# Batch 0's norms and routing placed inside the mixer's last steps; batch 1's rows and evictions shared by two engines

### What does this kernel compute?

```python
x = x + _layernorm(mixer(_layernorm(x)))        # state recurrence over L
h = _layernorm(x)
gate_logits = einsum('bsd,de->bse', h, Wg)      # 12 experts
topw, sel = top_k(gate_logits, 3); topw = softmax(topw)
y[e] = gelu(h @ Wup[e] + bup[e]) @ Wdown[e] + bdown[e]
x = x + _layernorm(sum_e cw[e] * y[e])
...                                             # linear recurrent layer, then a routed attention block
```

### What does the change do?

Batch 0's steps of the two norms are drawn to steps 20 to 25, and its statistics of the mixer result go into earlier steps. `LATE` puts its transposes, logits and ranks after steps 25 to 29. The routing that stood in one loop over the batches is now the functions `choose`, `members` and `places`, with the same operations, called for batch 0 in steps 27 to 30. Three of batch 0's scatters are issued ahead of the gating of the last group. For batch 1, VectorE takes half of the normalised rows and half of the evictions of the transposes, half of the statistics move to steps 25 and 29 or between additions, and the weights of the choice are computed after the list of experts. Batch 0's routing uses buffers of the expert pipeline.

```diff
@@ -202,6 +197,14 @@
...
+        NEC = E * BT
+        early = [b[:, i * NEC:(i + 1) * NEC] for b in HB + WUB[:1] for i in range(2)]
+        oh = [early[0:TOPK], [route(NEC) for _ in range(TOPK)]]
+        MK = [early[3], route(NEC)]
+        PI = [early[4], route(NEC)]
+        PO = [early[5], route(NEC)]
+        over_ = [early[6], route(NEC)]
+        RK = WUB[1][:, 0:2 * NEC]
...
@@ -421,8 +429,8 @@
         GATE = [[(1, 0)], [(1, 1)], [(1, 2)], []]
 
 
-        LATE = {31: [("T", 0), ("T", 1), ("T", 2), ("T", 3), ("logits", 0)]}
-        BLOCKS = GROUPS * 5 + BG + 1
+        LATE = {25: [("T", 0), ("T", 1)], 26: [("T", 2), ("T", 3)], 27: [("logits", 0)], 29: [("ranks", 0)]}
+        BLOCKS = GROUPS * 5 + BG + 2
...
 
+            def scatter(h, tiles):
+
+                for t in tiles:
+                    for k in range(TOPK):
+                        c = k * TILES + t
+                        pool.indirect_dma_start(slots_x, bass.IndirectOffsetOnAxis(posu[:, c:c + 1], 0),
+                                                NX[:, t * D:(t + 1) * D], None).then_inc(s_sx[h], 16)
+
             decayed_c(0)
             for k in range(TILES):
                 g, c = divmod(k, GT)
                 if k + 1 < TILES:
                     decayed_c(k + 1)
+                else:
+                    pool.wait_ge(s_zf, 16 * ZERO)
+                    pool.wait_ge(s_xn[1][0], BG)
+                    pool.wait_ge(s_pos, 1)
+                    scatter(0, range(AHEAD_OF_LAST))
                 if c == GT - 1:
                     gated(g)
 
-                if k in (26, 27):
-                    for r in (2 * (k - 26), 2 * (k - 26) + 1):
+                if k == 22:
+                    for r in range(BG):
                         pool.wait_ge(s_res[0][0], r + 1)
                         x = slice(r * GW, (r + 1) * GW)
                         pool.tensor_tensor(X[:, x], X[:, x], A[:, x], ALU.add).then_inc(s_X[0][0], 1)
             pool.wait_ge(s_CE, TILES)
 
-            pool.wait_ge(s_zf, 16 * ZERO)
-            for h in range(2):
-                pool.wait_ge(s_xn[1][h], BG)
-                pool.wait_ge(s_pos, h + 1)
-                for t in range(h * BT, (h + 1) * BT):
-                    for k in range(TOPK):
-                        c = k * TILES + t
-                        pool.indirect_dma_start(slots_x, bass.IndirectOffsetOnAxis(posu[:, c:c + 1], 0),
-                                                NX[:, t * D:(t + 1) * D], None).then_inc(s_sx[h], 16)
+            scatter(0, range(AHEAD_OF_LAST, BT))
+            pool.wait_ge(s_xn[1][1], HALF)
+            pool.wait_ge(s_xnd, BG - HALF)
+            pool.wait_ge(s_pos, 2)
+            scatter(1, range(BT, TILES))
...
@@ -740,6 +757,9 @@
                     v.wait_ge(s_res[0][b], g + 1)
                     x = slice((b * BG + g) * GW, (b * BG + g + 1) * GW)
                     v.tensor_tensor(X[:, x], X[:, x], A[:, x], ALU.add).then_inc(s_X[0][b], 1)
+                    if g >= 1:
+                        group_stats(X, b, g - 1, s_X[0][b])
+                group_stats(X, b, BG - 1, s_X[0][b])
 
             def add_to_x(e, b):
...
+            def choose(h):
...
+            def members(h):
...
+            def places(h, part):
...
+            def half_row(k):
 
                 if k == 20:
                     ask_for_r(0)
-                    group_stats(A, 0, 0)
-                    group_stats(A, 0, 1)
+                    group_stats(A, 0, 3)
                 elif k == 21:
-                    group_stats(A, 0, 2)
-                    group_stats(A, 0, 3)
-                elif k == 22:
-                    result_moments(0)
-                elif k == 24:
                     result_scale(0)
-                elif k == 27:
-                    group_stats(X, 0, 0, s_X[0][0])
-                    group_stats(X, 0, 1, s_X[0][0])
-                elif k == 28:
+                elif k == 23:
                     group_stats(X, 0, 2, s_X[0][0])
                     group_stats(X, 0, 3, s_X[0][0])
                     ask_for_root(0)
+                elif k == 24:
+                    finish_norm(0)
+
+            def first_row(k):
+
+                if k in (9, 13, 17, 25, 29):
+                    g = (k - 5) // GT
+                    b, g = (0, g - 1) if g <= 3 else (1, g - 5)
+                    v.wait_ge(s_oev, (b * BG + g + 1) * GT)
+                    group_stats(A, b, g)
+                if k == 20:
+                    result_moments(0)
+                elif k == 22:
+                    group_stats(X, 0, 0, s_X[0][0])
+                    group_stats(X, 0, 1, s_X[0][0])
+                elif k == 27:
+                    choose(0)
+                elif k == 28:
+                    members(0)
+                elif k == 29:
+                    places(0, 0)
                 elif k == 30:
-                    finish_norm(0)
+                    places(0, 1)
 
             v.memset(ST[0], 0.0).then_inc(s_upd, 1)
             decays(0)
@@ -920,6 +1099,7 @@
                     front(k + 1)
                 for gj in carried(CONV, g, c):
                     conv(*gj)
+                half_row(k)
                 back(k)
                 if k % PAIR == 1 and k // PAIR + 2 < TILES // PAIR:
                     decays(k // PAIR + 2)
...
+            v.wait_ge(s_oev, TILES)
+            ask_for_r(1)
+            group_stats(A, 1, 2)
+            group_stats(A, 1, 3)
+            result_moments(1)
+            result_scale(1)
+            add_result(1)
+            ask_for_root(1)
+            finish_norm(1)
+            v.wait_ge(s_cf, noff[0])
+            for g in range(HALF, BG):
+                for t in range((BG + g) * GT, (BG + g + 1) * GT):
+                    i = v.tensor_scalar(NX[:, t * D:(t + 1) * D], X[:, t * D:(t + 1) * D], RS[:, t:t + 1], NB[:, t:t + 1],
+                                        ALU.mult, ALU.add)
+                i.then_inc(s_xnd, 1)
             step(v.tensor_scalar(etf[:, :], iotaJ[:, :], total[:, 0:1], -1.0, ALU.subtract, ALU.max))
             settle()
             step(v.tensor_scalar(etf[:, :], etf[:, :], 1.0, float(E), ALU.add, ALU.min))
+            count_starts(0)
+            for g in range(HALF, BG):
+                k = BG + g
+                v.wait_ge(s_tr[1][1], g + 1)
+                v.tensor_copy(T[:, k * GW:(k + 1) * GW], PB[k % 2][:, :]).then_inc(s_Td, 1)
+            choose(1)
+            members(1)
+            places(1, 0)
+            places(1, 1)
+            count_starts(1)
             step(v.tensor_scalar(etc[:, FULL:ST_], etc[:, FULL:ST_], float(E), None, ALU.add))
...
@@ -1076,6 +1150,8 @@
             step(v.tensor_tensor(etf[:, :], etf[:, :], etc[:, :], ALU.add))
             settle()
             v.tensor_copy(eti[:, :], etf[:, :]).then_inc(s_et, 1)
+            weights(0)
+            weights(1)
             v.wait_ge(s_bias, 32)
             v.wait_ge(s_wup, 16 * 8)
             v.wait_ge(s_et, 1)
...
@@ -1456,6 +1532,8 @@
                 src = IN[n % 2][:, :]
                 if g == "T":
                     act.activation(T[:, j * GW:(j + 1) * GW], src, ACT.Copy).then_inc(s_ev, 1)
+                elif g == "ranks":
+                    act.activation(RK, src[:, 0:2 * NEC], ACT.Copy).then_inc(s_ev, 1)
                 elif g == "logits":
                     act.activation(LG[:, 0:E * BT], src[:, 0:E * BT], ACT.Copy).then_inc(s_ev, 1)
                 elif j < 3:
@@ -1511,22 +1589,29 @@
             def first_row(k):
 
                 h = slice(0, BT)
+                if k == 20:
+                    sqrt(SD[:, h], ssq[:, h])
+                elif k == 21:
+                    sqrt(SD[:, h], VR[:, h])
+                elif k == 22:
+                    for g in (2, 3):
+                        normalise(A, A, g, s_res[0][0])
+                elif k == 25:
+                    for g in (2, 3):
+                        normalise(NX, X, g, s_xn[1][0])
+
+            def last_row(k):
+
+                h = slice(0, BT)
                 if k == 21:
-                    sqrt(SD[:, h], ssq[:, h])
-                elif k == 23:
-                    sqrt(SD[:, h], VR[:, h])
-                elif k == 25:
                     coefficients()
                     for g in (0, 1):
                         normalise(A, A, g, s_res[0][0])
-                elif k == 26:
-                    for g in (2, 3):
-                        normalise(A, A, g, s_res[0][0])
-                elif k == 29:
+                elif k == 23:
                     sqrt(SD[:, h], VR[:, h])
-                elif k == 31:
+                elif k == 24:
                     coefficients()
-                    for g in range(BG):
+                    for g in (0, 1):
                         normalise(NX, X, g, s_xn[1][0])
 
             for k in range(TILES):
@@ -1542,6 +1627,7 @@
                     evict_out(g - 1, c)
                 for gj in carried(FILL, g, c) + LATE.get(k, []):
                     evict_in(*gj)
```

(222 more changed lines are left out.)

4 lines of the change are left out of this document (3 added, 1 removed).

### What did one profiled run look like?

The page is one execution under the profiler, slowest core; times in us unless marked ns, Lnnn a source line. Parts: engine busy times, 40 slices in busy tenths (PEclk is TensorE's granted clock), DMA queues, the critical chain, the costliest instruction groups (busy, mean ns, idle before and its releaser), DMA issues.

```text
span 802.1 us, 13727 instructions
## 1 busy us (share of the span) xinstructions
PE 483.5 (60%) x3100; PEld 395.4 (49%) x3101; DVE 477.8 (60%) x1504; ACT 371.1 (46%) x923; POOL 254.1 (32%) x282
## 2 busy tenths in 40 slices
PE   1847999988776050699999988888620022200252
PEld 1724566655556040599999988877310011100142
DVE  4038877798615626244444466666596975888351
ACT  4544566669462340355555554458740039330122
POOL 2001222324310777777100077600487500000000
PEclk9996799999675555699999999999955557555575
DMA  9621212322025111333222244321112301030000
GB/s 308 265 61 34 65 44 54 64 50 43 14 103 212 43 53 49 102 118 115 82 65 64 70 111 110 106 58 35 40 36 53 95 0 39 13 98 8 4 1 4
DMA packets 65721, 57.96 MB, mean 72 GB/s; under 512 B 8452, under 2 KB 52580, under 8 KB 65668
## 3 DMA queue, kind: packets, MB, share of 16 engines
q1 hardware_dynamic: 43876, 37.54, 15.9%
q0 software_dynamic: 6240, 12.73, 5.4%
q10 hardware_dynamic: 15552, 7.08, 3.1%
HBM read 30.46 MB, written 24.74 MB: 69 GB/s over the span
## 4 chain that ended last, share of the span: by engine, by line
PE 41%; DVE 18%; issue 14%; POOL 13%; ACT 7%; DMA 3%; ACTq 1%; SPq 0%; DVEq 0%; POOLq 0%
PE PB L1884 10%; PE PB L1871 10%; POOL F L646 7%; POOL slots_x L635 6%; PE PB L1738 4%; ACT A L1404 3%; DVE st L693 2%; PE PB L1793 2%; DVE F L819 2%; PE PB L1715 2%; PE PB L1791 2%; PE PB L1770 2%; PE PB L1758 1%; PE PB L1754 1%; PE PB L1780 1%
## 5 line engine op out<-in xcount | busy, mean ns | idle before, releaser
L1579 ACT ACTIVATE HB<-PB,bup 128x128 f32<-128x128 f32 x432 | 123.0, 370 | 96.2 <-PE PB L1871 62.4
L646 POOL DMA_INDIRECT F<-slots_y,posu x96 | 99.9, 1040 | 151.5 <-DMA slots_y<-YT 122.9
L1871 PE MATMUL PB<-XGT,WUB 128*128 128x128 f32 x864 | 118.1, 281 | 15.1 <-DVE WUB L1093 14.7
L1884 PE MATMUL PB<-F,HB 128*128 x864 | 120.0, 282 | 0.6 <-DVE YT L1103 0.5
L1871 PEld LDWEIGHTS PB<-XGT,WUB 128*128 128x128 f32 x864 | 106.5, 194 | 19.7 <-DVE WUB L1093 18.4
L635 POOL DMA_INDIRECT slots_x<-A,posu x96 | 94.7, 987 | 52.0 <-issue 29.0
L1884 PEld LDWEIGHTS PB<-F,HB 128*128 128x128 f32 x864 | 104.7, 191 | 4.0 <-issue 2.6
L1093 DVE COPY WUB<-F 128x512 f32 x108 | 47.4, 439 | 61.6 <-PE PB L1871 38.3
L1706 PE MATMUL PB<-ident,A 128*128 128x128 f32 x80 | 18.4, 384 | 107.0 <-ACT A L1404 107.0
L1706 PEld LDWEIGHTS PB<-ident,A 128*128 128x128 f32 x80 | 13.1, 197 | 112.1 <-ACT A L1404 97.3
L819 DVE SCALAR_TENSOR_TENSOR F<-F,WM 128x512 f32<-128x512 f32 x72 | 60.8, 847 | 1.7
(11 more groups left out here) (322 smaller groups left out, 959.9 us busy)
## 6 DMA issues: line engine op xcount, KB each, us to landing
slots_x<-zt SPq DMA_DIRECT2D x3, 2304.0 KB, 18.7
XG<-slots_x SPq DMA_DIRECT2D x108, 64.0 KB
slots_y<-YT ACTq DMA_DIRECT2D x108, 64.0 KB
F<-dec_rows SPq DMA_DIRECT2D x16, 258.0 KB, 3.1
F<-wup SPq DMA_DIRECT2D x4, 768.0 KB, 9.0
F<-wdown SPq DMA_DIRECT2D x4, 768.0 KB, 10.5
F<-dec_rows SPq DMA_DIRECT2D x32, 64.5 KB, 3.3
X<-u SPq DMA_DIRECT2D x8, 256.0 KB, 5.1
```

What stands on the lines that cost most here:

```text
L646: pool.indirect_dma_start(RG[:, (t * TOPK + k) * D:(t * TOPK + k + 1) * D], None, slots_y[0:made * P, :], bass.IndirectOffsetOnAxis(posu[: ...
L1579: m = act.activation(HB[i % 3][:, c * P:(c + 1) * P], PB[2 + i % 3][:, c * P:(c + 1) * P], ACT.Gelu, bias=bup[:, bass.ds(e * HC + c, 1)])
L1871: m = pe.matmul(PB[2 + i % 3][:, c * P:(c + 1) * P], WUB[i % 2][:, c * P:(c + 1) * P], XGT[i % 2][:, :], start=True, stop=True)
L1884: m = pe.matmul(b, HB[i % 3][:, c * P:(c + 1) * P], WD[:, bass.ds(e * HID + c * D, D)], start=(c == 0), stop=(c == HC - 1))
```

### How long did it take before?

| | before |
|---|---|
| median of 3 runs | 803.70 us |
| profiled execution, its own time | 803.79 us |
| its span in the trace | 802.1 us |
| TensorE busy, matmuls | 483.5 us (60%) |
| VectorE busy | 477.8 us (60%) |
| ScalarE busy | 371.1 us (46%) |
| GpSimd busy | 254.1 us (32%) |
| scatters to the slots, line 635 | 96 of 987 ns, 94.7 us busy |
| mean granted clock of TensorE | 0.782 of full speed |

### Did it help?

The changed kernel took 801.18 us (median of 20 runs, 794.38 to 810.58) against 808.34 us for the kernel before in the same session (20 runs, 800.75 to 815.86). The profiled execution has a span of 796.8 us.

A forecast was written before the change was run, and what follows sets the result against it. Batch 0's 48 serial GpSimd scatters were taken as the bound: block end near 306.5 instead of 323.4 us, 17 us, taken as 19 with a higher clock. From 803.70 this gave 784.5 us, range 776 to 797.

The forecast's parts named there:

- batch 0's 48 serial scatters on GpSimd gate the expert tiles: Before the first expert tile: it cannot load until 48 scatters are issued, one serial GpSimd block, 262.10 to 323.66 us.
- batch 1's routing would be hidden: Batch 1's routing beside batch 0's scatters: expert list near 301 us, before the block ends, so it stays hidden.
- its sharing worth nothing: Batch 1's shared rows and evictions: routing some 7 us shorter, but that gain stays hidden too.
- The estimate of when it ends: Batch 1's routing: starting near 254.5 us, it ends near 296, the expert list near 301.
- So I let the logits, four transposed groups and ranks lengthen the mixer by about 11 us, and waits between logits, choice and ranks by another 4: Mixer steps 20 to 30: with these costs step 31 ends near 246.5 us, where it ended near 231.6.
- what I priced at nothing: Batch 0's norms, put into mixer steps 20 to 30: the forecast names no lengthening of the mixer for them.
- Three scatters have gone ahead: GpSimd at the mixer's end, until about 249 us: three scatters already issued, 45 remain, 45 x 1.28 = 57.6 us.
- I had the block end at 306.5: Batch 0's scatter block on GpSimd: ends near 306.5 us instead of 323.4, 17 us sooner.
- A higher clock in the fuller steps could add some microseconds: TensorE's granted clock in the mixer's fuller steps: a rise adds some microseconds of gain; 17 us was taken as 19.
- ScalarE, already full, delays the evictions of each step: Mixer steps, strongest way to not be faster: with VectorE blocking and weight-load collisions, block starts near 260, time about 801 us.
- The weight loads: At the first scatters, part of the strongest way to not be faster: weight loads collide with them; no separate size.

### Why was the prediction wrong?

The main cause of the small gain: the work put into the mixer's loop was mostly not hidden. Between the state updates of steps 19 and 31 the loop grew from 66.7 to 88.4 us, so of the 29.3 us that had stood between the last update and batch 0's places, and were to be hidden in the loop, 21.7 came back inside it, 13.7 of them already with the norms alone drawn forward. The places were ready 8.0 us sooner, the first expert matmul started 6.8 us sooner (322.57 against 329.37), and the kernel took 0.9928 of its time, some 6 us less, not 19.

- That batch 0's 48 serial scatters on GpSimd gate the expert tiles was right. The last of them was issued at 317.04 instead of 323.66, and the time moved with it.
- That batch 1's routing would be hidden and its sharing worth nothing was right within what the runs can tell. With batch 1's part alone the kernel took 1.0004 of the time before (0.9959 to 1.0048), though its places came 8.7 us sooner after batch 0's. The estimate of when it ends (places near 296, list near 301) was 12 and 11 us early: the chain took 40.0 us as forecast, but began at 268.34 instead of 254.5. The expert list, begun at 312.04, was ready only about 5 us ahead of the issue of the last scatter.
- The step that failed first was "So I let the logits, four transposed groups and ranks lengthen the mixer by about 11 us, and waits between logits, choice and ranks by another 4". It left out the norms, although it had read that ScalarE was full (9.76 of 10 us) just where they were to go; 3.2 of these 9.76 us were eight of the norm rows themselves. With batch 1's part and the norms drawn into steps 20 to 25, but nothing else of batch 0, the loop grew by 13.7 us (17.7 against batch 1's part alone) and the time stood at 1.0050 (0.9994 to 1.0107), no gain. Transposes and logits added 5.3 us and routing 2.7 (differences between single traces, which scatter by some 4 us): what I priced at 15 cost about 8, and what I priced at nothing cost 13.7.
- The second failure was "Three scatters have gone ahead". VectorE finishes the places just ahead of the last update, and with the longer loop both came at 253 us. No scatter was hidden: all 48, and the 2.49 us of gating that had been done at 239 before, lie behind 254.15. I had the block end at 306.5 (the sum, 249 and 57.6, gives 306.6) instead of 323.4 (the trace has 323.66), and the last update at 246.5; the chain left the block at 317.04, 10.5 us later, of which 6.6 are the loop (253.1 against 246.5) and 3.8 the three scatters at 1.28 us each.
- "A higher clock in the fuller steps could add some microseconds" went the other way. The granted clock of the stretch was 0.71 instead of 0.82.
- "ScalarE, already full, delays the evictions of each step" was named as the strongest way to fail, with a block that starts near 260 and a time of 801. That ScalarE holds TensorE up came true in part, as the waits below show, but the block started at 254.15. The weight loads did not hold up the first scatters, which start 1.26 to 1.31 us apart from 260.51 to 276.99, while 331 GB/s were moved (slice 13 of the changed kernel's page, 259 to 279 us). That the median is 801.18 is luck: the kernel before took 808.34 us in the same session, and 0.9928 of the 803.70 that the forecast started from is 797.9.

The norms did not bring much new work into the loop. The kernel before had 21 of batch 0's 32 row activations there too: eight at 196.29, eight at 200.36, and five of the last sixteen.

```profile
196.29 3.18 ACT L1404 ACTIVATE A<-A,NB,RS 128x128 f32<-128x128 f32 x8
200.36 3.19 ACT L1404 ACTIVATE A<-A,NB,RS 128x128 f32<-128x128 f32 x8
...
229.86 1.59 ACT A L1404 x5
231.68 4.33 ACT A L1404 x11
```

With the norms alone drawn earlier ScalarE is busy 46.56 us in the loop instead of 42.80. What changed is where the rows stand. Before, TensorE's waits on ScalarE, added up over the loop from its timeline, were 1.2 us, the longest this one:

```profile
193.27 0.41 PE L1754 MATMUL PB<-ident,F 128*128 128x128 f32 x2 [0.69 <-ACT F L1490]
```

and its longest wait, 2.43 us beside the eight rows of 200.36, was for VectorE. With the norms drawn earlier the waits on ScalarE are 7 to 8 us (7.3 in the changed kernel, 8.1 with the norms alone). The longest of the changed kernel is 3.06 us. ScalarE takes eight rows and then a table load before the Silu and the next rows:

```profile
182.37 3.17 ACT L1480 ACTIVATE A<-A,NB,RS 128x128 f32<-128x128 f32 x8
185.44 0.35 ACT L1568 COPY F<-PB 128x256 f32<-128x256 f32 x1
185.81 1.28 ACT L1561 ACT_TABLE_LOAD   x1
187.11 0.63 ACT L1561 ACTIVATE F<-F 128x512 f32<-128x512 f32 x1
187.65 3.17 ACT L1480 ACTIVATE A<-A,NB,RS 128x128 f32<-128x128 f32 x8
```

TensorE stands idle for that Silu, then works at 1.2 GHz, at which the two groups of the output's projection take 1.01 and 1.20 us; at full clock, in step 19, they took 0.61 and 0.69:

```profile
165.46 0.61 PE L1891 MATMUL PB<-ones,F 128*128 128x1 f32 x4
165.92 0.69 PE L1893 MATMUL PB<-WM,F 128*128 128x128 f32 x4
...
184.29 0.49 PE L1880 MATMUL PB<-F 64*128 64x128 f32 x4
187.84 0.66 PE L1854 MATMUL PB<-ident,F 128*128 128x128 f32 x2 [3.06 <-ACT F L1561]
...
189.26 1.01 PE L1891 MATMUL PB<-ones,F 128*128 128x1 f32 x4
190.13 1.20 PE L1893 MATMUL PB<-WM,F 128*128 128x128 f32 x4
```

That ScalarE's rows are on the path is shown by a cut. Without 24 of the 32 row activations and without the square roots on ScalarE, the changed kernel took 0.9801 of the time before instead of 0.9928, its loop was 7.1 us shorter, and TensorE's waits on ScalarE fell from 7.3 to 1.5 us. Much of what this cut takes out had been in the loop before as well, so it is not the price of drawing the norms earlier. That the lower clock lengthens the loop is not shown. With matmuls of no use placed in TensorE's waits, its time at half clock in the loop, worked out from the mean granted clock, fell from 51 to 27 us and its busy time by 4.6 us, but the loop fell by 4.0 us, as much as single traces differ by, and the time by no measurable amount (0.9903, interval 0.9859 to 0.9947). The three traces without early norms or with filled waits show a clock of 0.82 to 0.84 in this stretch, and the five with early norms and unfilled waits 0.68 to 0.75. How much of the 21.7 us each would give back by itself is not settled: each kernel has one trace, and the clock differs from execution to execution. Nor was VectorE's share of the moved work, whose order in the steps changed too, tried by itself.

The Trainium skill, "TensorE: Matmul & The Clock Gate", section "HAM oscillation — how this bites in real kernels", describes bursts of matmuls broken by waits for DMA, after each of which TensorE starts again at the slow clock. Here the waits are for ScalarE and VectorE. The run with filled waits agrees (0.84 against 0.71), but in the changed kernel the clock also fell at about 170.5 us, where in the 50 us before TensorE had waited no more than 0.78 us at a time.

The Trainium skill, "ScalarE: Activation LUTs", section "What ACT_TABLE_LOAD costs", gives 1283 ns for the load and a drain of about 1380 ns more. The trace agrees on the load (1.28 us) and shows no drain: the load begins at 185.81, as the copy before it ends, and the Silu at 187.11 starts 1.30 us later. The measurement decides.

### What carries over to other kernels?

Work moved out of a serial tail into a loop is only gained where every engine it touches has room in those very steps. Here the norms, on an engine read as full, had been priced at nothing, and the loop grew by 13.7 us with them, though most of their rows had been in it before. The place in an engine's queue, ahead of what another engine waits for, counts as much as the busy time. Price each moved piece on each engine's queue, and where TensorE bounds the loop, add what its matmuls cost if its clock falls (66.4 us busy instead of 57.5 for the same 316 records). An issue placed "ahead" of the loop's end is ahead only if its input is ready there: compare the two times, not the two lines.

### What did the runs show of the hardware?

The executions of one kernel differ, and the longer ones mostly have the lower granted clock: the changed kernel took 794.38 us at a mean clock of 0.786 and 805.36 us at 0.774. The 1.4% between these two exceeds the 0.7% of this change, so a single execution of each kernel would not have told its sign. Also, with 24 added matmuls the clock of a stretch was 0.84 instead of 0.71, and TensorE was busy for 70.6 us instead of 75.3 (one trace of each): more matmuls, less busy time.
